# First router of a graph and mixture-of-experts kernel: its logits as a sum of two parts, one of them found beside the second convolution, and the groups' routing at other slots

### What is the reference?

```python
edge_index = jnp.stack([src, dst])
x = x + _L0_gnn_ref(_layernorm(x), W1, b1, W2, b2, edge_index)
x = x + _L0_ffn_ref(_layernorm(x)[None], router_w, w1, b1, w2, b2)[0]
...
# _L0_gnn_ref: conv, relu, conv
h = x @ W
out = segment_sum(h[s] * (dinv[s] * dinv[d])[:, None], d) + b
...
# _L0_ffn_ref
logits = tokens @ router_w.T
probs = softmax(logits)
rw, re = top_k(probs, 2)
rw = rw / rw.sum(-1)
for e in range(8):
    h = gelu(tokens @ w1[e] + b1[e])
    out = out + combine[:, e:e+1] * (h @ w2[e] + b2[e])
```

### What does the change do?

The logits of the normalised x are 1/root times (x r - mean * sum of r), and x r is x0 r + dinv (A (W2 r)). The best two experts do not depend on the factor 1/root, so `choose` leaves it out, and the difference of the two best logits is multiplied by it once for all tiles.

1. Beside turns 4 to 53 of conv 2, one item each is transposed, copied and multiplied by r: 49 tiles of x0 and W2 itself (`flip`, `even_flip`, `logits`, `LEARN`); beside turn 54 the last product and the column sums of r (`weight_sums`). VectorE copies the 50 results and the sums once (`known`), and puts W2 r behind W2 as 8 columns.
2. `project` has 264 columns in place of 256. `add_sums` has one more small operation, on the 8 columns. The transposes, copies and logit products of the normalised tiles are gone.
3. Group 0's and group 1's steps stand at other turns of conv 2, group 2's sums before slot 0. `choose` comes before the second half of `moments`.
4. Groups 3 to 6 begin at slots 5, 18, 32 and 45, and place at slots 19, 32, 46 and 59 (before: begin at 9, 21, 34 and 45, place at 27, 39, 52 and 63). Group 2 places at slot 3 (before: 14).
5. The residuals of groups 0 and 1, 14 operations of ScalarE, all stand behind slot 6.

```diff
-                        PAIRS = -(-GT // 2)
-                        SUMS_AT = {2: 0, 3: 9, 4: 21, 5: 34, 6: 45}
+                        SUMS_AT = {3: 5, 4: 18, 5: 32, 6: 45}
                         PROJECT = {f + j: g * GT + j for g, f in SUMS_AT.items() for j in range(GT)}
...
-                        PLACE = {14 if g == 2 else f + 18: g for g, f in SUMS_AT.items()}
-                        QUEUE = {(15 if g == 2 else f + 19) + k: (g, k) for g, f in SUMS_AT.items() for k in range(2)}
+                        MOMENTS = {f + 8 + 3 * k: (g, k) for g, f in SUMS_AT.items() for k in range(2)}
+                        CHOOSE = {f + 9 + k: (g, k) for g, f in SUMS_AT.items() for k in range(2)}
+                        RANK = {2: 2, **{f + 11: g for g, f in SUMS_AT.items()}}
...
+                        PLACE = {3: 2, **{f + 14: g for g, f in SUMS_AT.items()}}
+                        QUEUE = {**{3 * (g - 1) + g // 2 + k: (g, k) for g in (1, 2) for k in range(2)},
+                                 **{f + 15 + k: (g, k) for g, f in SUMS_AT.items() for k in range(2)}}
...
-                            for n in range(GT, 2 * GT):
-                                residual(a, n)
+                            for n in range(2 * GT + 2, 3 * GT):
+                                even_node(a, n)
...
-                                if i in TURN:
-                                    even_flip(a, TURN[i])
...
+                                if i == FIRST_FULL - 1:
+                                    for n in range(2 * GT):
+                                        residual(a, n)
...
+                        def flip(t, n):
                             if n >= 2:
+                                t.wait_ge(s_flat.sem, s_flat.base + n - 1)
+                            rows = xs[:, n, :] if n < NT else gw2[:]
+                            for k in range(KD):
+                                m = t.transpose(flip_place(n)[:, k * P:(k + 1) * P], rows[:, k * P:(k + 1) * P], ident[:])
                             m.then_inc(s_flip.sem, 1)
...
                         def ranks(t, g):
                             t.wait_ge(s_sel.sem, s_sel.base + g + 1)
+                            if g:
+                                t.wait_ge(s_counted.sem, s_counted.base + g)
...
                         def tensor_beside(t, q):
+                            n = q - LEARN
+                            if 0 <= n < ITEMS:
+                                flip(t, n)
+                            if 1 <= n <= ITEMS:
+                                logits(t, n - 1)
+                            if n == ITEMS:
+                                weight_sums(t)
                             if q == LAST_TURN - 5:
+                                project_group(t, 0)
                             if q == LAST_TURN - 3:
-                                router(t, 0)
+                                ranks(t, 0)
+                                project_group(t, 1)
                             if q == LAST_TURN - 1:
+                                ranks(t, 1)
...
                             t.wait_ge(s_added.sem, s_added.base + 2 * TURNS)
-                            router(t, 1)
-                            ranks(t, 1)
+                            project_group(t, 2)
...
                         def add_sums(v, c, n):
                             v.wait_ge(s_mapped.sem, s_mapped.base + n + 1)
+                            v.scalar_tensor_tensor(of_node[:, n, :], logit_place(n), dinv[:, n:n + 1], of_node[:, n, :],
+                                                   ALU.mult, ALU.add).then_inc(c.sem, c.up())
...
                             if q == LAST_TURN - 3:
+                                normalise_group(v, 0)
+                                place(v, c, 0)
+                                queue(v, c, 0, 0)
+                                for n in range(GT, 2 * GT):
                                     add_sums(v, c, n)
                             if q == LAST_TURN - 2:
+                                moments(v, c, 1, 0)
+                                choose(v, c, 1, 0)
+                                choose(v, c, 1, 1)
+                                moments(v, c, 1, 1)
                             if q == LAST_TURN - 1:
+                                normalise_group(v, 1)
+                                place(v, c, 1)
                                 queue(v, c, 0, 1)
...
-                            moments(v, c, 1, 0)
-                            moments(v, c, 1, 1)
+                            for n in range(2 * GT, 3 * GT):
+                                add_sums(v, c, n)
+                            moments(v, c, 2, 0)
+                            choose(v, c, 2, 0)
+                            choose(v, c, 2, 1)
+                            moments(v, c, 2, 1)
+                            normalise_group(v, 2)
```

More of the change, by code:

```diff
@@ L983, in logits @@
-                        def logits(t, q):
-                            t.wait_ge(s_flat.sem, s_flat.base + q + 1)
-                            if q % PAIRS == 0 and q:
-                                t.wait_ge(s_counted.sem, s_counted.base + q // PAIRS)
-                            for j, n in enumerate(pair(q)):
-                                for k in range(KD):
-                                    m = t.matmul(raw_place[:, n % GT * EXPERTS:(n % GT + 1) * EXPERTS], xnt[q % 2][:, (j * KD + k) * P:(j * KD + k + 1) * P], rw[:, k, :],
-                                                 start=(k == 0), stop=(k == KD - 1))
-                            m.then_inc(s_logit.sem, 1)
@@ L993, in router, with project_group @@
-                        def router(t, g):
-                            for p in range(PAIRS + 1):
-                                if p < PAIRS:
-                                    flip(t, g * PAIRS + p)
-                                if p:
-                                    logits(t, g * PAIRS + p - 1)
+                            t.matmul(both_place(n), xat[n % 4][:], gw2[:], start=True, stop=True).then_inc(s_mapped.sem, 1)
+                        def project_group(t, g):
+                            for n in range(g * GT, (g + 1) * GT + 1):
+                                if n < (g + 1) * GT:
+                                    upright(t, n)
+                                if n > g * GT:
+                                    project(t, n - 1)
@@ L1000, in ranks, with weight_sums @@
+                        def weight_sums(t):
+                            for k in range(KD):
+                                m = t.matmul(known_place[:, ITEMS * EXPERTS:], every, rw[:, k, :], start=(k == 0), stop=(k == KD - 1))
+                            m.then_inc(s_logit.sem, 1)
                         def ranks(t, g):
                             t.wait_ge(s_sel.sem, s_sel.base + g + 1)
+                            if g:
+                                t.wait_ge(s_counted.sem, s_counted.base + g)
@@ L1355, in readdress @@
                                     v.tensor_reduce(down_by[:, w], later, AX, ALU.add).then_inc(c.sem, c.up())
-                            moments(v, c, 1, 0)
-                            moments(v, c, 1, 1)
-                            for n in range(GT, 2 * GT):
-                                normalise(v, n)
-                            choose(v, c, 1, 0)
-                            choose(v, c, 1, 1)
-                            place(v, c, 1)
-                            queue(v, c, 1, 0)
-                            queue(v, c, 1, 1)
+                            for n in range(2 * GT, 3 * GT):
[5 more added lines that the diff above has]
+                            normalise_group(v, 2)
                             for i in range(SLOTS + 2):
@@ L1369, in moe_vector @@
                                 if i in MOMENTS:
[L1370 to L1374 removed]
+                                    moments(v, c, *MOMENTS[i])
+                                if i in CHOOSE:
+                                    choose(v, c, *CHOOSE[i])
+                                if i in NORMAL:
+                                    for n in range(*NORMAL[i]):
                                         normalise(v, n)
[L1376 to L1379 removed]
                                 if i in PLACE:
```

164 lines of the change are left out of this document (72 added, 92 removed).

### What does the profiler show before the change?

The page is one execution under the profiler, slowest core; times in us unless marked ns, Lnnn a source line. Parts: engine busy times, 40 slices in busy tenths (PEclk is TensorE's granted clock), DMA queues, the critical chain, the costliest instruction groups (busy, mean ns, idle before and its releaser), DMA issues. The chain is left out here.

```text
span 4398.0 us, 48675 instructions
## 1 busy us (share of the span) xinstructions
PE 2724.8 (62%) x12600; PEld 2171.8 (49%) x12600; DVE 2137.8 (49%) x4305; ACT 1112.2 (25%) x2832; POOL 2600.9 (59%) x2731
## 2 busy tenths in 40 slices
PE   5333333333333333334788899867777778767998
PEld 4333333333333333333677544456666666656776
DVE  7322222223322222223456544468888888874566
ACT  6111111111001101111344322144444444425222
POOL 6677777777677777777333322077777777752000
PEclk9656655665556555666799999978788887875999
DMA  4411111112211111111468654444444444440000
GB/s 128 114 53 53 53 53 53 53 53 67 77 53 53 53 53 53 53 53 53 133 205 256 199 203 189 163 135 140 135 140 136 139 137 135 141 125 25 17 21 21
DMA packets 217304, 437.04 MB, mean 99 GB/s; under 512 B 54180, under 2 KB 128292, under 8 KB 210245
## 3 DMA queue, kind: packets, MB, share of 16 engines
q0 software_dynamic: 102016, 246.46, 19.7%
q1 hardware_dynamic: 69044, 137.00, 8.8%
q10 hardware_dynamic: 45968, 50.31, 4.0%
HBM read 332.04 MB, written 107.31 MB: 100 GB/s over the span
## 5 line engine op out<-in xcount | busy, mean ns | idle before, releaser
L1413 POOL DMA_INDIRECT ring<-t_gcn,idx x1564 | 1479.8, 946 | 497.4 <-issue 476.7
L1487 PE MATMUL psum<-ring,big 128*128 x3328 | 751.1, 418 | 1223.9 <-SPq L1423 1215.2
L1487 PEld LDWEIGHTS psum<-ring,big 128*128 128x128 f32 x3328 | 700.0, 321 | 1276.0 <-issue 1276.0
L1799 POOL DMA_INDIRECT xs_ring<-t_msg,idx x832 | 800.8, 962 | 380.5 <-issue 250.3
L1519 DVE TENSOR_TENSOR big<-big,psum 128x1024 f32 x208 | 254.0, 1221 | 1430.9 <-PE psum L1487 1430.2
L1446 ACT COPY psum<-zero_sum 128x1024 f32<-128x1024 f32 x208 | 211.0, 1015 | 1739.9 <-DVE big L1519 1722.0
L1932 PE MATMUL psum<-xs_ring,a_hot 128*128 128x264 f32 x1456 | 413.5, 445 | 0.0
L1932 PEld LDWEIGHTS psum<-xs_ring,a_hot 128*128 128x128 f32 x1456 | 334.5, 230 | 77.0
L1686 PE MATMUL psum<-big,a_xnt 128*128 128x512 f32 x784 | 354.6, 595 | 0.5 <-ACT a_xnt L1658 0.5
L222 DVE TENSOR_TENSOR big<-dloc,psum 128x1024 f32<-128x1024 f32 x208 | 252.4, 1214 | 4.3 <-PEq L705 4.3
L2065 DVE TENSOR_TENSOR xs_ring<-xs_ring,psum 128x2048 f32<-128x2048 f32 x104 | 235.9, 2269 | 0.8 <-ACT psum L1858 0.8
(11 more groups left out here) (435 smaller groups left out, 4368.6 us busy)
## 6 DMA issues: line engine op xcount, KB each, us to landing
t_msg<-a_rows SPq DMA_DIRECT2D x49, 1056.0 KB, 4.0
big<-t_w ACTq DMA_DIRECT2D x105, 256.0 KB, 3.4
a_near<-t_near SPq DMA_DIRECT2D x52, 512.0 KB, 4.1
ring<-t_gcn,idx POOLq DMA_INDIRECT x1564, 2.5
ring<-t_tok SPq DMA_DIRECT2D x105, 128.0 KB, 3.0
t_y<-ring ACTq DMA_DIRECT2D x105, 128.0 KB, 3.5
xs_ring<-t_msg,idx POOLq DMA_INDIRECT x832
xs_ring<-in_x SPq DMA_DIRECT2D x7, 896.0 KB, 11.4
```

Source lines behind the costliest of these rows:

```text
L1413: g.indirect_dma_start(out=ring[:, p % HALF_RING * 8 + j, :], out_offset=None, in_=t_gcn[conv], in_offset=bass.IndirectOffsetOnAxis(ap=idx ...
L1487: m = t.matmul(opened[:, bass.ds(to[j], ROW_BYTES)].bitcast(F32), hot[q % 2][:, j, :], ring_bytes[:, bass.ds(at[j], ROW_BYTES)].bitcast(F3 ...
L1799: g.indirect_dma_start(out=ring[:, slot, :, :].rearrange("p h c -> p (h c)"), out_offset=None, in_=t_msg, in_offset=bass.IndirectOffsetOnA ...
```

### How fast was the old version?

| | |
|---|---|
| Median of 3 runs | 4405.02 us (4402.37 to 4407.53) |
| The profiled execution | 4399.84 us |
| Its span | 4398.0 us |
| Granted TensorE clock over the span | 0.745 of full speed |
| Busy: TensorE, VectorE, ScalarE, GpSimd | 2724.8, 2137.8, 1112.2, 2600.9 us |
| Line 1413, 1564 gathers | 1479.8 us busy, 946 ns each |
| Line 1487, 3328 passes | 751.1 us busy, 1223.9 us idle before them |

### What did the forecast say?

GpSimd's gathers were taken to bound conv 2, and TensorE the slots. A gain of 10 us up to slot 8 and 55 in slots 8 to 104 made 65: 4335 us, 4340 by the median, range 4326 to 4368.

### Did it help?

The edit saved 1.3% of the run time.

The changed kernel takes 4350.52 us, median of 4 runs (4342.34 to 4353.61); the kernel before took 4406.27 on the same chip (4402.37 to 4408.32). The ratio is 0.9872, 95% interval 0.9855 to 0.9889: faster by 1.3%, 56 us of the 65 forecast. The profiled execution has 4342.34 us, 8 under its median, and a span of 4340.5 where the kernel before had 4398.0.

| stretch | before | after | difference | predicted |
|---|---|---|---|---|
| start to turn 98's matmuls | 2064.4 | 2060.8 | -3.6 | 0 |
| turn 98 to slot 0 | 84.8 | 85.0 | +0.3 | -13 |
| slots 0 to 7 | 29.8 | 34.3 | +4.4 | +3 |
| slot 8 to the last `down` | 280.9 | 226.1 | -54.8 | -55 |
| all behind it | 1938.1 | 1934.3 | -3.8 | 0 |

The account below looks back on a forecast made before the run.

Parts of the forecast that it names:

- the start: Up to slot 8: slot 0 begins 13 us earlier, of which 10 us are left at slot 8.
- Slots 8 to 104: Slot loop from slot 8 to the last `down`: 226 us after 280.9, so 55 us less.
- 12 us kept for waits: Slot loop: of 39.6 us of waits and half-clock slots 12 stay, 7 small ones and 5 for transfers from slot 59.
- 33 us of kept waits at most: Slot loop: upper bound of the waits that stay, all that transfers can cause, where 12 us were taken.
- 7 added at its upper end: Upper end of the 8-in-10 range, 4340 + 21 + 7 = 4368, said to reach over rivals 1 and 2.
- rival 4: Tokens and tiles late again, start gains nothing; only the router's work, 25 + 1 + 1, is gone: 4378 us, chance 0.05.
- 305 GB/s: From slot 59, 23 slots: 17 MB at this rate take 56 us where TensorE needs 47; 5 us of waits taken.
- Rival 1: Transfers become the slot loop's bound; at 250 GB/s it takes 245 us, 19 less gained: 4359 us, chance 0.15.
- group 1's seven sums at 2103.5 (1.07 each): VectorE in conv 2's last turns: group 1's seven `add_sums`, 1.07 us each, end at 2103.5.
- head start: Slot 0 begins 13 us earlier, near 2136 where it began at 2149.18; 10 us of it are left at slot 8.
- rival 2: Head start lost to VectorE's lists before the first `leave` and ScalarE's 14 residuals: 10 us less gained, 4350 us, chance 0.15.
- Rival 3: Work beside conv 2's turns not covered: 51 turns longer by up to 2.2 us each, 4452 us, chance 0.03.

Follow-up runs that it names:

- the fifth experiment: Changed kernel with two transposes and two router products put back before each projection from tile 21 on, results overwritten: 4357.83 us, ratio 0.9905.
- the fourth experiment: Changed kernel with light router kept, but groups 3 to 6 begun and groups 2 to 6 ranked and placed at the earlier kernel's slots: 4379.85 us, ratio 0.9959.
- the first experiment: Changed kernel with a bank of its own for the transposed sums of groups 0 to 2, and the wait this needs: 4328.38 us, ratio 0.9842.
- The second experiment: Changed kernel with the 14 residuals one to a slot at slots 15 to 18, 26 to 31 and 39 to 42: 4336.88 us, ratio 0.9857.
- The third: Changed kernel with the first half of group 1's queue put before group 2's sums on VectorE: 4341.9 us, ratio 0.9871.

### Why was the prediction right, and where it wasn't?

The time, the sign and the largest term held. 4340 was forecast, 65 us less than before; 56 were measured, 9 short and inside the range. One term of the sum, the start, failed outright: 10 us of gain were forecast up to slot 8, and 4.7 of loss came.

**Slots 8 to 104: right, in part by luck.** 226 was forecast and 226.1 measured. Bare slots stay at 1.98 and one with a projection is 2.53 long, so 0.55 where 0.56 was taken. The 12 us kept for waits were 14.7: 7.9 of waits, none of them for transfers, for which 5 had been kept, and 7.1 of them for ScalarE, where VectorE's scores and addresses had been blamed; 1.8 for the half-clock slot 8 (4.32 us, 2180.08 to 2184.40); and 5 of losses under 0.5 each. The four ranks were 2.3 (0.6 each) in place of 4.8, which makes up for it. That no slot waits for tokens is as foretold, though the places come 4 to 11 slots earlier (27, 39, 52, 63 and 14 against 19, 32, 46, 59 and 3) and not "6 to 12". Two figures of the range, the 33 us of kept waits at most and the 7 added at its upper end, stand in the prediction without a working. And the split into terms that would each be taken off was loose. With the old dates the lighter work gives 16 us, with the new ones 12 (the fifth experiment's figure, for slightly less work); the dates give 39 with the lighter work (264.8 to 226.1). Work and dates aren't independent: lighter slots at old dates turn a part of the gain into longer waits for tokens. The "25 + 1 + 1" of rival 4 was therefore too high; the fourth experiment, its nearest case, lies at 0.9959, some 18 us under the kernel before, 2.4 of them already at slot 8.

**The transfers: the ceiling was set too low, and it didn't matter.** The prediction took 305 GB/s for the stretch from slot 59 and 5 us for it. Between 2300 and 2350 us the engines moved 337 at a share of 0.98, and no wait of TensorE there is for a transfer. Its "densest 10 us" weren't the densest either: the trace of the kernel before has 336 GB/s from 2330 to 2340, and 352 from 2329 to 2339, so a row near 358 was there. The highest 10 us of a trace that seldom asks for more is a floor for the rate, not its limit. The Trainium skill (DMA: Bandwidth & Descriptors, Where 436 GB/s comes from) has about 358 GB/s for a core's HBM traffic. Over 50 us the trace comes within 6% of it with 337, and within 4% from 2290 to 2340 (345). From 2295 to 2315 it shows 396, above the page's figure, at a DMA share of 1.07; a share over 1 says that so short a window counts somewhat too much, so whether the figure is a limit here stays open. Rival 1, with 250, is out.

**The start: the step that failed.** What failed is the pace of a tile: "group 1's seven sums at 2103.5 (1.07 each)", and the same for group 2's projections. They come 2.07 apart, only the last 1.0 behind its forerunner: group 1's seven take 12.4 us (2098.96 to 2111.33) and not 7.5. 1.07 came from group 0 in the earlier trace rows, 0.97 and 0.10 for the new operation, but this row held under another wait: in the kernel before `upright` of group 0 waited for ScalarE's copy alone. In the changed kernel `upright` waits, in TensorE's order, for the sums of the tile two before, and the projection behind it waits too. Group 1's transposes in the kernel before had a longer wait, for the sums of the tile directly before, and came 1.95 to 2.63 us apart; these rows were not read:

```profile
2117.31 0.33 PE L966 MATMUL psum<-ident,big 128*128 128x128 f32 x1 [0.66 <-DVE xs_ring L1106]
...
2119.26 0.48 PE L966 MATMUL psum<-ident,big 128*128 128x128 f32 x1 [0.58 <-DVE xs_ring L1106]
...
2121.89 0.47 PE L966 MATMUL psum<-ident,big 128*128 128x128 f32 x1 [0.58 <-DVE xs_ring L1106]
```

All three groups are so slow now, and the first experiment shows the price: 10.3 us at the last turn's matmuls and 13.3 at slot 0, the whole of the head start. Counted from turn 98, the last turn's matmuls came at 64.3 and not at 53.1, slot 0 at 85.0 and not at 71.6, slot 8 at 119.3 and not at 104.6; with the bank of its own these are 54.2, 71.9 and 104.9. Group 2's scatters, foretold near 2153, began at 2163.57, 14 us late by the same count.

**The waits in slots 0 to 7: right.** 34.3 us against 33 forecast (the 2136 and 2169 of the sum): the wait before the ranks was 4.67 (3.6 forecast), and the one behind slot 6 5.42 (6), ended by ScalarE. The second experiment confirms the second: 14 copies in one place cost 8.0 us in slots 7 and 8, and spread out at most 0.9. The third shows that the first had a twin, which the prediction named in its rival 2 (VectorE's lists ahead of the first `leave`) but didn't price.

**Rival 2 came half true.** Its result, the head start lost, is what the profile shows: slot 8 is at 2180.08, 1.1 us later than before, and counted from turn 98 it is 4.7 later, so more than the head start was lost. Its cause was another: not the lists and the residuals, which took what was foretold, but the pace of the sums ahead of slot 0. Its 4350 is the median that was measured on that chip, by the ratio 4349 against the 4405.02 of the forecast. The profiled sum alone (65 less the 14.7 that turn 98 to slot 8 is off) makes 50; the measured 56 has an interval of 49 to 64. What lies between can't be told from the runs' own spread.

**Conv 2's turns: right.** GpSimd's waits are still only its issue, and a doubled load doesn't show either. Rival 3 is out with a margin of at least as much again.

### What carries over to other kernels?

Before a duration is carried from a row to changed code, compare what the instruction waits for in both: the operations of `add_sums` were nearly the same, and one wait moved from the second matmul to the first doubled the time of a tile. A pair of buffers shared by two uses ties them in the issuing engine's order, and a place of its own for the quick one, with the shorter wait that it allows, gave back 14 of 4343 us. Distances in a table that are written in steps (slots) but must cover a fixed time (14 scatters, 18 us) have to be written anew when the steps get shorter; here that was worth more than the work taken out.

### What did the runs show beside?

The issue of a DMA can hold up the engine that issues it. On ScalarE a slot's store (line 919) takes 0.45 us at the median from 2180 to 2406 us, but over 0.6 in five of 99 cases, up to 1.63; a weight load (line 914) takes 0.34, and twice 1.11 and 1.91. The copy behind 2309.77's issue of 1.24 begins 0.10 behind its end, and TensorE's wait of 1.04 at 2311.63 ends with that copy; in the same way a wait of 1.18 at 2327.88 stands behind an issue of 0.91 at 2326.36. What is over the common length, 0.8 and 0.5, is less than the wait in both cases. Not every such wait has this cause: ahead of the longest, 1.24 at 2228.15, the issues have their common length and only begin late; and the longest store, 1.63 at 2222.51, has no wait of TensorE behind it. The kernel before has ten stores over 0.6 among 99, at fewer GB/s, so dense traffic alone doesn't explain them; whether another queue for the stores would end these waits wasn't tried.

A wait is paid twice in the clock too, in the changed kernel as before: behind the 5.42 us, slot 8 took 4.32 us, with a granted clock of 0.50 (the 1.2 GHz level) from 2180.08 to 2182.40. Where the residuals no longer cause that wait, slots 7 and 8 are 8.0 us shorter, not 5.4.
